# Late queries and values beside the maximum scores, keys first, in a two-layer attention and mixer kernel

**Profiler page.** The page is one execution under the profiler, slowest core; times in us unless marked ns, Lnnn a source line. Parts: engine busy times, 40 slices in busy tenths (PEclk is TensorE's granted clock), DMA queues, the critical chain, the costliest instruction groups (busy, mean ns, idle before and its releaser), DMA issues.

```text
span 7411.6 us, 121340 instructions
## 1 busy us (share of the span) xinstructions
PE 7002.8 (94%) x47488; PEld 2443.1 (33%) x47488; DVE 6213.9 (84%) x11861; ACT 4699.4 (63%) x5759; POOL 222.3 (3%) x89
## 2 busy tenths in 40 slices
PE   6999899999899989999989998999999999899998
PEld 3222362222422236222232224622233222462222
DVE  7999649996799954999679995499967999549996
ACT  2777535777377753577737775357773777436776
POOL 1000000000000000000000000000000000000000
PEclk8999998999799999899989999989998999998999
DMA  5000012000400001100040000210004000020100
GB/s 153 18 18 1 1 34 70 18 18 13 126 18 18 1 1 53 51 18 18 13 126 18 18 1 1 68 36 18 18 13 126 18 18 1 1 87 17 25 12 24
DMA packets 182802, 242.90 MB, mean 33 GB/s; under 512 B 15041, under 2 KB 160449, under 8 KB 182209
## 3 DMA queue, kind: packets, MB, share of 16 engines
q1 hardware_dynamic: 182208, 234.91, 11.5%
HBM read 124.75 MB, written 109.05 MB: 32 GB/s over the span
## 4 chain that ended last, share of the span: by engine, by line
DVE 74%; PE 19%; ACT 3%; issue 3%; DMA 0%; DVEq 0%; SPq 0%; ACTq 0%
DVE pmax L838 67%; PE ps L1114 4%; PE ps L1123 3%; PE ps L1381 3%; ACT work L565 2%; PE ps L1205 2%; PE ps L1148 1%; PE ps L1236 1%; PE ps L1320 1%; PE ps L1301 1%; PE ps L1178 1%; PE ps L1225 1%; DVE st_words L976 1%; DVE mparts L816 1%; DVE mrow L830 1%
## 5 line engine op out<-in xcount | busy, mean ns | idle before, releaser
L838 DVE TENSOR_REDUCE pmax<-ps 128x1 f32<-128x512 f32 x8192 | 5083.7, 683 | 45.7 <-DVE mrow L830 18.9
L565 ACT ACTIVATE work<-ps 128x1024 f32<-128x1024 f32 x4096 | 3995.8, 1021 | 1552.7 <-PE ps L1205 1540.7
L1205 PE MATMUL ps<-work,k 64*128 64x512 bf16 (+1 forms) x16384 | 3194.6, 380 | 6.5 <-ACT work L565 0.6
L1225 PE MATMUL ps<-k,work 64*128 64x512 bf16 x8192 | 2990.6, 401 | 74.0 <-DVE pmax L838 72.0
L1236 PE MATMUL ps<-work 128*32 128x512 f32 x16384 | 2181.9, 605 | 4.8 <-ACT work L565 4.8
L1205 PEld LDWEIGHTS ps<-work,k 64*128 64x128 bf16 (+1 forms) x16384 | 964.2, 94 | 2095.5 <-ACT work L565 1584.0
L1225 PEld LDWEIGHTS ps<-k,work 64*128 64x128 bf16 x8192 | 768.4, 94 | 1476.9 <-DVE pmax L838 1240.4
L1236 PEld LDWEIGHTS ps<-work 128*32 128x32 f32 x16384 | 322.3, 108 | 508.7 <-issue 496.5
L856 DVE RECIPROCAL rden<-ps 128x16 f32<-128x16 f32 x128 | 32.4, 253 | 466.8 <-PE ps L1301 464.9
L774 DVE CAST work<-ps 128x512 bf16<-128x512 f32 x192 | 127.3, 687 | 207.9 <-PE ps L1150 111.5
L1123 PE MATMUL ps<-work,wfc 128*128 128x512 f32 x512 | 223.2, 594 | 10.0 <-ACT work L501 10.0
(11 more groups left out here) (142 smaller groups left out, 3471.4 us busy)
## 6 DMA issues: line engine op xcount, KB each, us to landing
k_lead<-work SPq DMA_DIRECT2D x128, 256.0 KB, 3.0
q_lead<-work SPq DMA_DIRECT2D x128, 256.0 KB, 3.1
k<-k_lead SPq DMA_DIRECT2D x48, 512.0 KB, 6.7
work<-q_lead SPq DMA_DIRECT2D x48, 512.0 KB, 11.8
k_rest<-work SPq DMA_DIRECT2D x64, 256.0 KB, 3.4
q_rest<-work SPq DMA_DIRECT2D x64, 256.0 KB, 2.8
k<-k_rest SPq DMA_DIRECT2D x48, 256.0 KB, 7.7
work<-q_rest SPq DMA_DIRECT2D x48, 256.0 KB, 12.9
```

Source lines behind the costliest of these rows:

```text
L565: act.activation(prob[:, g % 2, 2 * half:2 * half + 2, :], ps[:, E_BANK + 2 * half:E_BANK + 2 * half + 2, :], ACT.Exp)\
L838: ve.tensor_reduce(pmax[:, at:at + 1], ps[:, bank, :], AX.X, ALU.max).then_inc(max_free, 1)
L1205: return pe.matmul(ps[:, E_BANK + 2 * (h % LOW) + h // LOW, :], k6[rows, at_k:at_k + P], q6[rows, at_q:at_q + CH], start=not rest, stop=bo ...
L1225: pe.matmul(ps[:, bank, :], q6[lead_rows(h), at_q:at_q + P], k6[lead_rows(h), at_k:at_k + CH], start=True, stop=True).then_inc(max_ready, 1)
```

**Starting point.**

| | before |
|---|---|
| time, median of 3 (us) | 7415.28 (7415.19 to 7415.59) |
| the profiled execution: time, span (us) | 7413.89, 7411.6 |
| PE, DVE, ACT, POOL busy (us) | 7002.8, 6213.9, 4699.4, 222.3 |
| mean granted PE clock | 0.953 |
| DVE reductions of the ring (L838), share of the chain that ended last | 67% |

**Task.**

```python
x = x + 0.5 * attn(layernorm(x))
x = x + mixer(layernorm(x))
x = x + 0.5 * attn(layernorm(x))

def attn(x):                      # 16 heads of 16 values
    q, k, v = (heads(x @ W.T + b) for W, b in ((Wq, bq), (Wk, bk), (Wv, bv)))
    q = (q / norm(q) + query_embedding) * softplus(temperature)
    p = softmax(q @ k.T / sqrt(16))
    h = merge(p @ v)
    gate = sum of the top 3 routed gates and the shared gate, from softmaxes of h
    return (h * gate) @ Wp.T + bp
```

**Patch.** Only the queries of chunk 0 and the keys of all chunks are made ahead of the ring. The keys' parts use two staging buffers and more PSUM banks in turn. The queries of chunks 1 to 3 and the values, by tiles of 128 rows, are made in 42 steps beside the first 85 ring elements, one step after every second element; the splits of those queries are copied by ACT alone. The ring starts when the first keys and queries are in and waits for the keys by quarters. The bias of the values is added as a product row instead of a sum by POOL, and POOL's sum of `bp` and the residual comes after the second chunk's maxima. The shift rows of the first chunk (`mrow`) are stored ahead of the last chunk's queries. The diff's core:

```diff
-XV_BANK, Q_BANK, K_BANK, QT_BANK = 0, 2, 4, 6
+X_BANK, V_BANK, QT_BANK = 0, 0, 6
+K_BANK, Q_BANK = (4, 2, 4, 6), (2, 4, 4, 4)
+Q_STEPS, Q_JOBS = 12, 4
...
+        STEPS = (NT + 4 * LEAD) // 2
+        def q_step(c):
+            return Q_STEPS * (c - 1)
+        def value_of(step):
+            turn, at = divmod(step, Q_STEPS)
+            t = (Q_STEPS - Q_JOBS - 1) * turn + at - Q_JOBS
+            return t if Q_JOBS <= at < Q_STEPS - 1 and t < KT else None
...
 SP
+                store_k_lead(0)
+                store_k_rest(0)
+                load_k_lead(0)
+                store_q_lead(0)
+                store_k_lead(1)
+                load_q_lead(0, 1, q_in[0])
+                store_q_rest(0)
+                store_k_rest(1)
+                load_k_lead(1)
+                load_k_rest(0)
+                load_q_rest(0, 1, rest_in)
+                for c in range(2, C):
+                    store_k_lead(c)
+                    load_k_rest(c - 1)
+                    store_k_rest(c)
+                    load_k_lead(c)
+                load_k_rest(C - 1)
+                for c in range(1, C):
+                    if c == C - 1:
+                        load_mrow(0)
+                    store_q_lead(c)
+                    store_q_rest(c)
+                    if c == 1:
+                        load_q_lead(1, 2, q_in[1])
+                        load_q_rest(1, 2, q_more_in)
+                load_q_lead(2, C, q_more_in)
+                load_q_rest(2, C, q_more_in)
...
 POOL
-                gp.wait_ge(max_ready, NT // 4)
-                for c in range(C):
-                    gp.wait_ge(v_copied, 2 * (c + 1))
...
-                    gp.tensor_tensor(rows, rows, bias, ALU.add).then_inc(v_ready, 1)
...
-                gp.wait_ge(v_ready, C)
+                gp.wait_ge(mrow_ready, 2)
...
 DVE
+                def beside(step):
+                    if step == 2:
+                        part("k", 3, 1)
+                    if step == 4:
+                        part("k", 3, 2)
+                    for c in range(1, C):
+                        for a in range(2):
+                            if step == q_step(c) + 3 + 2 * a:
+                                square_sums(c, a)
+                            if step == q_step(c) + 8 + a:
+                                scaled(c, a)
+                        if step == q_step(c) + 7:
+                            norm(c)
...
+                    if tile % 2 == 1 and n * NT + tile < 2 * STEPS:
+                        beside((n * NT + tile) // 2)
...
 PE
+                for j in range(TPC):
+                    query(0, j)
+                keys(0)
+                turn_next(1)
+                leave("k", 0, 0)
+                turned_queries(0)
+                leave("k", 0, 1)
+                keys(1)
+                leave("q", 0, 0)
+                turn_next(2)
+                leave("k", 1, 0)
+                leave("q", 0, 1)
+                keys(2)
+                leave("k", 1, 1)
+                turn_next(3)
+                leave("k", 2, 0)
+                keys(3)
+                leave("k", 2, 1)
+                def beside(step):
+                    if step == 1:
+                        leave("k", 3, 0)
+                    if step == 3:
+                        leave("k", 3, 1)
+                    for c in range(1, C):
+                        at = step - q_step(c)
+                        if 0 <= at < Q_JOBS:
+                            query(c, at)
+                        if at == 11:
+                            turned_queries(c)
+                        for i in range(2):
+                            if at == 13 + 2 * i:
+                                leave("q", c, i)
+                    t = value_of(step)
+                    if t is not None:
+                        value(t)
...
-                pe.wait_ge(v_copied, 2 * C)
-                pe.wait_ge(first_in, PAIR_IN * C)
+                pe.wait_ge(xt_sb, 2 * C)
+                pe.wait_ge(part_act["k"][2], 2)
+                pe.wait_ge(part_dve["k"][2], 2)
+                pe.wait_ge(q_in[0], PAIR_IN)
                 for e in range(RING_PRO):
...
+                    if n == 0 and tile is not None and tile % (NT // C) == 0:
+                        pe.wait_ge(k_in[tile // (NT // C)], PAIR_IN)
+                    if n == 1 and tile == 0:
+                        pe.wait_ge(q_in[1], PAIR_IN)
                     element(e)
...
+                    if tile is not None and tile % 2 == 1:
+                        beside((n * NT + tile) // 2)
```

More of the change, by code:

```diff
@@ L132, in build @@
         wmlp = sb("wmlp", [P, HT, D])
-        bv, bp = (sb(n, [P, D]) for n in ("bv", "bp"))
+        bp = sb("bp", [P, D])
         neg_ident = sb("neg_ident", [P, P], BF16)
         ones = sb("ones", [P, CH], BF16)
-        bias_rows = sb("bias_rows", [P, 3, D], BF16)
-        bq_rows, bk_rows, emb_rows = (bias_rows[:, i, :] for i in range(3))
+        bias_rows = sb("bias_rows", [P, 4, D], BF16)
+        bq_rows, bk_rows, emb_rows, bv_rows = (bias_rows[:, i, :] for i in range(4))
         brs = sb("brs", [P, NGATE + NSH])
@@ L183, in build @@
         xn = region(4).rearrange("p (t d) -> p t d", d=D)
-        PARTS_W = KIN * 3 * CH // 2
         tmp = region(3, 2 * PARTS_W)
-        kst = tmp[:, 0:PARTS_W].bitcast(BF16).rearrange("p (a r t) -> p a r t", a=KIN, r=3)
+        kst = [words.bitcast(BF16).rearrange("p (a r t) -> p a r t", a=KIN, r=3)
+               for words in (tmp[:, 0:PARTS_W], stage_words[:, :])]
         qst = tmp[:, PARTS_W:2 * PARTS_W].bitcast(BF16).rearrange("p (a r t) -> p a r t", a=KIN, r=3)
@@ L233, in build @@
         q_ps, k_ps, v_ps, qt_ps = sem("q_ps"), sem("k_ps"), sem("v_ps"), sem("qt_ps")
-        v_copied, v_ready, q_ss = sem("v_copied"), sem("v_ready"), sem("q_ss")
-        lead_stored = {x: [sem(f"{x}_lead_stored{kt}") for kt in range(KIN)] for x in "kq"}
-        rest_stored = {x: [sem(f"{x}_rest_stored{kt}") for kt in range(KIN)] for x in "kq"}
+        v_copied, q_ss = sem("v_copied"), sem("q_ss")
+        lead_stored, rest_stored = (
+            {x: [[sem(f"{x}_{name}_stored{kt}{turn}") for turn in range(2)] for kt in range(KIN)] for x in "kq"}
+            for name in ("lead", "rest"))
         part_act = {x: [sem(f"{x}_act_part{i}") for i in range(TRIPLE)] for x in "kq"}
         part_dve = {x: [sem(f"{x}_dve_part{i}") for i in range(TRIPLE)] for x in "kq"}
+        q_late = [sem(f"q_late{i}") for i in range(TRIPLE)]
         left = {x: [sem(f"{x}_left{i}") for i in range(2)] for x in "kq"}
@@ L241, in build @@
         q_sq, q_rn, q_done = sem("q_sq"), sem("q_rn"), sem("q_done")
-        ops_loaded, first_in, k_last_in, q_more_in, rest_in = (
-            sem(n) for n in ("ops_loaded", "first_in", "k_last_in", "q_more_in", "rest_in"))
+        ops_loaded, q_more_in, rest_in = (sem(n) for n in ("ops_loaded", "q_more_in", "rest_in"))
+        k_in = [sem(f"k_in{c}") for c in range(C)]
+        q_in = [sem(f"q_in{c}") for c in range(2)]
         qk_ready, exp_done = sem("qk_ready"), sem("exp_done")
@@ L263, in build, with wait_stored @@
         NCONST = 24
+        STEPS = (NT + 4 * LEAD) // 2
[5 more added lines that the diff above has]
+            return t if Q_JOBS <= at < Q_STEPS - 1 and t < KT else None
+        def wait_stored(eng, x, kt, c, lead=True, rest=True):
+            if lead:
+                eng.wait_ge(lead_stored[x][kt][c % 2], LEAD_OUT * (c // 2 + 1))
+            if rest:
+                eng.wait_ge(rest_stored[x][kt][c % 2], REST_OUT * (c // 2 + 1))
         def waited(eng):
@@ L318, in ffn, with k_cut, q_cut @@
             def ffn(b, s, layer):
-                def parts_cut(x, part, c):
-                    sp.wait_ge(part_act[x][part], c + 1)
-                    sp.wait_ge(part_dve[x][part], c + 1)
+                def k_cut(part, c):
+                    sp.wait_ge(part_act["k"][part], c + 1)
+                    sp.wait_ge(part_dve["k"][part], c + 1)
+                def q_cut(part, c):
+                    if c == 0:
+                        sp.wait_ge(part_act["q"][part], 1)
+                        sp.wait_ge(part_dve["q"][part], 1)
+                    else:
+                        sp.wait_ge(q_late[part], 2 * c)
                 def store_k_lead(c):
-                    parts_cut("k", 1, c)
+                    k_cut(1, c)
                     for kt in range(KIN):
@@ L358, in load_k_rest @@
                     load_rows(k6, k_rest, REST, 0, 1, c * CH, (c + 1) * CH, rest_in)
                 def load_q_lead(c0, c1, loaded):
-                    sp.wait_ge(lead_stored["q"][0], LEAD_OUT * c1)
+                    for c in range(c0, c1):
+                        wait_stored(sp, "q", 0, c, rest=False)
                     load_rows(q6, q_lead, LEADING, 0, 0, c0 * CH, c1 * CH, loaded)
                 def load_q_rest(c0, c1, loaded):
-                    sp.wait_ge(rest_stored["q"][0], REST_OUT * c1)
+                    for c in range(c0, c1):
```

(198 more changed lines are left out.)

122 lines of the change are left out of this document (41 added, 81 removed).

**Predicted.** TensorE and split chains were taken to bound the first stage, VectorE the second and the loop. Per block 31 - 13 - 3 = 15 us, eight blocks 120 us: 7295 us, 8 in 10 between 7235 and 7370.

**Effect.** The kernel now needs 1.4% less time.

The changed kernel takes 7309.73 us, the kernel before 7415.43 us: 0.9858 times (95% interval 0.9841 to 0.9875), 105.7 us less.

The account below looks back on a forecast made before the run.

Parts of the forecast that it names:

- What bounds the first stage, ahead of the ring: Stage before the first reduction: TensorE, busy 63.6 of 69.9 us, and the chains of splits bound it.
- 31 us to be won by the first reduction: Stage ahead of the ring: first reduction 36 to 42 us into the block instead of 70.
- What ends it: End of the first stage: the first queries' product, norm, turn, splits, store and load, hidden before, will end last.
- the exposed chain: The first queries' product-to-load chain, expected to end last, after TensorE's remaining work of about 27 us.
- The second stage, the ring up to its steady loop: First 85 reductions: VectorE gets 13 us more work, total 66 us against TensorE's about 60; stalls 3 us.
- its stalls: Second stage: some stalls over three banks, 3 us a block.
- The clock: Second stage: TensorE's added 36 us and 85 score products, at full clock instead of 0.56, take about 60 us.
- the named danger: Second stage: clock stays at 0.56, TensorE limits, about 105 us instead of 52, kernel near 7590 us; slower 0.09.
- POOL's sum "off the path": The bias row and POOL's sum were said to stay off the path, with no cost or gain counted.
- the sum: Per block: 31 us won ahead, less 13 us of VectorE work and 3 us of stalls.
- 15 us a block: Net gain forecast for each of eight blocks, 120 us in all, giving 7295 us.

**Why the prediction was right in sum, and which steps missed.**

The main cause of the 105.7 us is the place of the value products. Made ahead of the ring of maxima, where TensorE bounds the stage, they cost 14.1 us in each of 8 blocks; beside the first 64 reductions, where the late queries are made too, they cost nothing: that stretch took 53.1 us with them and 56.4 us without. With the values put ahead and the same products run once more beside the ring, thrown away, the kernel took 7418.3 us, the time of before (ratio 1.0002); with them beside alone it takes 7309.7 us.

- **What bounds the first stage, ahead of the ring: right.** TensorE was said to bound it, and 31 us to be won by the first reduction; 34.3 us were (68.4 to 34.1 us). The first reduction was put at 36 to 42 us into the block and came just ahead of that, at some 35 us counted from the same point.
- **What ends it: wrong.** It was said that the chain of the first queries (product, norm, splits, store, load) would end last. Their load had landed about 2 us before TensorE was through with the last chunk's keys, which stand ahead of the first score product in its order; in the block shown VectorE came 2.4 us later still, with two copies of keys and 0.9 us of waiting for a staging buffer that was being stored. TensorE had 30.7 us of work there where 27 had been estimated, and about 3 us of idle time where the exposed chain had been given about 12 (36 to 42 us less the 27): two errors that partly cancel.
- **The second stage, the ring up to its steady loop: the reason half right, the size too small.** VectorE's added work was put at 13 us and its stalls at 3 us a block. To the 96th reduction the piece grew by 18.7 us; without POOL's sum, which the change took out of it in half of the blocks (below), it would have been some 21 us. Up to the 65th reduction it is 16.7 us (38.6 to 55.3): VectorE's busy time rose by 11.8 us (38.6 to 50.4), and 4.9 us are waits for TensorE. The stage was thought VectorE's with TensorE a little below; it is both engines'. Without the late queries' norms, 6 us of VectorE's work, the kernel took 7293.6 us, 2.0 us a block less; with half of each value product left out, 8.5 us of TensorE's (16 x 0.53), 7295.7 us, 1.8 us a block less, though there the clock fell too, to 0.91 to 0.99.
- **The clock: right that it rises, and the named danger real in part.** The granted clock of the first 64 reductions went from 0.50 (the 1.2 GHz level) to 1.00. The case in which it stays low was named as the way to a slower kernel; with the value products taken out of that stretch it fell to 0.77, the stretch took 3.3 us longer, and the kernel, with the values ahead, took 7454.9 us, slower than before. The page "TensorE: Matmul & The Clock Gate" of the Trainium skill (What's actually happening) says that the throttled state is the default and activity releases it; the trace agrees, 0.77 with the value products gone from the stretch and 0.99 with the same products run there again for nothing, which brought it back to 52.9 us.
- **POOL's sum "off the path": wrong.** In the four first-layer blocks of before, VectorE's copy of the maxima stood until POOL's 8.8 us sum was over, 4.8 us instead of 0.2. The sum moved alone, in the kernel before, took the stretch from the 64th to the 96th reduction in these blocks from 25.3 to 21.1 us, 17 us over four blocks, and the kernel to 7407.4 us, 9.6 us less. The Trainium skill's "SBUF — State Buffer" (Who interferes with whom) says that VectorE's copies can need a port pair that it shares with GpSimd, that the holder keeps it for a whole instruction, and that a reduction never needs it; the trace agrees: the copy ended 0.1 us after the sum, while the reduction beside it kept its 0.7 us.
- **Left out of the sum: the block's end.** New semaphores raised TensorE's clears at the end of a block from 50 to 64, and the gap ahead of the turns from 7.85 to 9.40 us, 12 us over 8 blocks. With 41 of the clears given to POOL the gap was 4.57 us and the kernel took 7256.5 us.

So 15 us a block were forecast and 13.2 measured (12.7 between the two traces), with errors of both signs: 3.3 us more won ahead, some 5 us more paid beside the ring, 2.1 us a block won by POOL's place, 1.5 us lost by clears, 1 us by setup and the rest. That they nearly cancelled is luck.

What the late queries, the order of the keys and the other parts bring without the values is nearly nothing: with the values ahead, a block won 19.8 us up to the first reduction and paid 22.0 us up to the 96th; with the clock held by the thrown-away products it won 20.2 and paid 18.1 us, and the time was that of before. Of these parts only POOL's sum and the clears were tried singly. The reverse, values beside and all queries ahead, was not tried; whether the values alone would hold the clock is open.

**What to carry to other kernels.**

Moving work out of a stage that one engine bounds pays when the engine has time in the stage it goes to; where two engines hand work to each other there, neither's busy time is the price: 6 us of work taken from one brought 2 us here, the rest became waiting for the other. On TensorE ask also what a move does to the clock of both stages: here, with the values ahead, products whose results were thrown away made the kernel 36.6 us faster (7454.9 to 7418.3 us). Count semaphore clears at a seam, and look for GpSimd's long operations under small VectorE copies, before calling either off the path.

**What the runs showed of the hardware.**

- A semaphore clear on TensorE costs about 0.12 us, and the profile shows it as idle time that waits for nothing: 50, 64 and 23 clears gave 6.62, 8.28 and 3.41 us.
- Taking TensorE work away can lengthen a stage: 16 value products fewer beside the ring dropped the granted clock from 1.00 to 0.77 and made 64 reductions 3.3 us longer (53.1 to 56.4 us); the same products put back with their results unused gave 0.99 and 52.9 us.
- Two VectorE copies of 128x8 elements from SBUF to SBUF took 4.9 us while an 8.8 us GpSimd sum ran, against 0.25 us without it.
